# Gathering the cross attention's heads: three banks in place of two, and another place in the steps

### What is the reference?

```python
q = x @ Wq + bq                      # 128 x 256, 16 heads of 16
k, v = projections of the context    # 12544 x 256
p = exp(q_h @ k_h.T - max)           # per head: 128 x 12544
o_h = (p @ v_h) / sum(p)             # numerator / denominator
x = x + heads(o) @ Wo + bo
```

### What was edited?

The gather is split in two functions. Denominators go to banks 0 and 1 by turns, numerators to bank 2. The first group needs the end of the maxima's reductions, as before. From the third group on the denominators wait for the reciprocal two groups back (it has read the bank); from the second on the numerators wait for the multiplication of the group before. A table says after which unit of the last head each product is issued; `-1` is the step of units 194 and 195, `9` that of 204 and 205. Before, the first four gathers stood after steps 3, 5, 7 and 9. VectorE's reciprocal now waits for the denominators alone.

```diff
+GATHER_AT = {-1: (("den", 0), ("num", 0)), 1: (("den", 1),), 3: (("num", 1), ("den", 2)), 5: (("den", 3),),
+             7: (("num", 2),), 9: (("num", 3),)}
...
-            def gather_heads(n):
+            def gather_dens(n):
                 lo, hi = HEAD_GROUPS[n]
                 pe.wait_ge(c_ev, hi)
-                if n == 0:
+                if n < 2:
                     pe.wait_ge(c_red, 2 * EXPS)
                 else:
+                    dve_s.wait(pe, f"den_inv{n - 2}")
+                pe_s.done(nc.tensor.matmul(bank[:, n % 2, 0:(hi - lo) * T], part(const, CONST_COLS, "den_four"),
+                                           o_part[:, lo:hi, :], start=True, stop=True), f"dens{n}")
+
+            def gather_nums(n):
+                lo, hi = HEAD_GROUPS[n]
+                if n >= 1:
                     dve_s.wait(pe, f"oT4_{n - 1}")
-                width = (hi - lo) * T
-                moving = o_part[:, lo:hi, :]
-                nc.tensor.matmul(bank[:, 1, 0:width], part(const, CONST_COLS, "den_four"), moving, start=True, stop=True)
-                pe_s.done(nc.tensor.matmul(bank[:, 0, 0:width], part(const, CONST_COLS, "sum_four"), moving,
-                                           start=True, stop=True), f"heads{n}")
+                pe_s.done(nc.tensor.matmul(bank[:, 2, 0:(hi - lo) * T], part(const, CONST_COLS, "sum_four"),
+                                           o_part[:, lo:hi, :], start=True, stop=True), f"nums{n}")
...
-                if gathered < len(HEAD_GROUPS) - 1 and exps[0] >= EU * (H - 1) + 2 + 2 * gathered:
-                    gather_heads(gathered)
-                    gathered += 1
+                for what, n in GATHER_AT.get(exps[0] - EU * (H - 1), ()):
+                    (gather_dens if what == "den" else gather_nums)(n)
             for e in waiting:
                 weigh(e)
-            for n in range(gathered, len(HEAD_GROUPS)):
-                gather_heads(n)
+            gather_dens(len(HEAD_GROUPS) - 1)
+            gather_nums(len(HEAD_GROUPS) - 1)
...
-                pe_s.wait(dve, f"heads{n}")
-                link(V.reciprocal(den_inv[:, 0:width], bank[:, 1, 0:width]))
+                pe_s.wait(dve, f"dens{n}")
+                done(V.reciprocal(den_inv[:, 0:width], bank[:, n % 2, 0:width]), f"den_inv{n}")
+                pe_s.wait(dve, f"nums{n}")
...
-                    ins = V.tensor_tensor(oT4[:, at:at + count, :], near(bank[:, 0, 0:width]),
+                    ins = V.tensor_tensor(oT4[:, at:at + count, :], near(bank[:, 2, 0:width]),
```

More of the change, by code:

```diff
@@ L185 @@
 kv1 num_den gated1_t proj1 xn3_t gates expand0 expand1 contract0 expand2 contract1 expand3 contract2 expand4
-contract3 contract4 xn4_t q4 q4_first q4_stack heads0 heads1 heads2 heads3 heads4 proj4 xn5_t xr_t gated5 qkv5 ff5 rot_t scores5_0 scores5_1 scores5_2
+contract3 contract4 xn4_t q4 q4_first q4_stack dens0 nums0 dens1 nums1 dens2 dens3 nums2 nums3 dens4 nums4 proj4 xn5_t xr_t gated5 qkv5 ff5 rot_t scores5_0 scores5_1 scores5_2
 scores5_3 y5 y5_t proj5 xn6_t p6 h6 q6 out6"""
@@ L198 @@
 kv_blocks var_att gated1 gT x2 var3 xn3 xT3 g_neg hid0 hid1 mixed0 hid2 mixed1 hid3 mixed2 hid4 mixed3 x3 var4
-xn4 xT4 q4_parts q_first oT4_0 oT4_1 oT4_2 oT4_3 oT4_4 x5 var5 xn5 xT5 ss5 xr xrT rot k_blocks5 scoreT0 scoreT1 scoreT2
+xn4 xT4 q4_parts q_first den_inv0 oT4_0 den_inv1 oT4_1 den_inv2 oT4_2 den_inv3 oT4_3 den_inv4 oT4_4 x5 var5 xn5 xT5 ss5 xr xrT rot k_blocks5 scoreT0 scoreT1 scoreT2
 scoreT3 gn_var y5n yT x5b var6 xn6 xT6 pT qT2 x6"""
@@ L1035, in _ @@
             turn_maxima(0)
-            waiting, gathered = [], 0
+            waiting = []
             for exps, turns in step_plan():
```

### What did one profiled run look like?

The page is one execution under the profiler, slowest core; times in us unless marked ns, Lnnn a source line. Parts: engine busy times, 40 slices in busy tenths (PEclk is TensorE's granted clock), DMA queues, the critical chain, the costliest instruction groups (busy, mean ns, idle before and its releaser), DMA issues. The chain is left out here.

```text
span 959.0 us, 20842 instructions
## 1 busy us (share of the span) xinstructions
PE 830.4 (87%) x8310; PEld 660.1 (69%) x8310; DVE 647.3 (67%) x1226; ACT 535.6 (56%) x921; POOL 109.6 (11%) x125
## 2 busy tenths in 40 slices
PE   3999999999999999649749679999999999988656
PEld 3888878878788787439439447777777777765354
DVE  3656668878788788853144478888988878844341
ACT  2778787777878878612011026766767666662100
POOL 1322222222222222000010000000000000000010
PEclk9999999999999999879559659999999999995666
DMA  3366535745556445448590636877888978300000
GB/s 102 117 173 175 162 108 149 200 115 164 159 151 172 131 117 144 79 121 342 93 230 27 141 93 152 171 169 190 174 169 170 187 169 174 135 2 1 1 1 5
DMA packets 87061, 127.91 MB, mean 133 GB/s; under 512 B 12010, under 2 KB 76524, under 8 KB 86190
## 3 DMA queue, kind: packets, MB, share of 16 engines
q1 hardware_dynamic: 86964, 126.58, 52.4%
HBM read 86.97 MB, written 39.57 MB: 132 GB/s over the span
## 5 line engine op out<-in xcount | busy, mean ns | idle before, releaser
L1780 DVE TENSOR_REDUCE unit_max<-bank 128x1 f32<-128x512 f32 (+1 forms) x390 | 238.3, 655 | 43.0 <-PE bank L973 40.4
L1316 ACT ACTIVATE prob<-bank 128x1024 f32<-128x1024 f32 (+1 forms) x208 | 192.3, 973 | 105.2 <-PE bank L997 105.0
L665 PE MATMUL bank<-hc_high,w_high 128*128 128x256 f32 x392 | 116.5, 297 | 8.6 <-POOL hc_low L1371 8.4
L1013 PE MATMUL bank<-prob,vals 128*32 128x128 f32 x3136 | 120.7, 297 | 0.0
L973 PE MATMUL bank<-k_stack,q_stack 49*128 49x512 f32 (+1 forms) x416 | 107.6, 515 | 13.9 <-DVE unit_max L1780 8.0
L997 PEld LDWEIGHTS bank<-q_stack,k_stack 49*128 49x128 f32 x1568 | 106.4, 194 | 18.0 <-ACT q_stack L1308 7.6
L665 PE MATMUL bank<-hc_low,w_high 128*128 128x256 f32 x392 | 112.1, 286 | 0.0
L665 PE MATMUL bank<-hc_high,w_low 128*128 128x256 f32 x392 | 111.7, 285 | 0.0
L997 PE MATMUL bank<-q_stack,k_stack 49*128 49x128 f32 x1568 | 106.5, 273 | 4.5 <-ACT q_stack L1308 3.6
L1013 PEld LDWEIGHTS bank<-prob,vals 128*32 128x32 f32 x3136 | 89.7, 118 | 24.9 <-issue 20.5
L1483 DVE SCALAR_TENSOR_TENSOR normed<-bank,b_centered,rstd_wide 128x256 f32<-128x256 f32 x196 | 85.4, 478 | 26.2 <-ACT rstd_wide L1183 26.2
(11 more groups left out here) (305 smaller groups left out, 1260.0 us busy)
## 6 DMA issues: line engine op xcount, KB each, us to landing
k_stack<-k_scratch SPq DMA_DIRECT2D x288, 96.0 KB, 4.4
vals<-v_scratch SPq DMA_DIRECT2D x16, 833.0 KB, 5.6
v_scratch<-vst SPq DMA_DIRECT2D x12, 1088.0 KB, 9.4
hc_raw<-in_ctx_t SPq DMA_DIRECT2D x49, 256.0 KB, 3.1
k_scratch<-k_high SPq DMA_DIRECT2D x49, 256.0 KB, 3.4
k_scratch<-k_low SPq DMA_DIRECT2D x49, 256.0 KB, 3.6
k_stack<-k_scratch SPq DMA_DIRECT2D x96, 104.0 KB, 3.7
w_ffn<-in_l SPq DMA_DIRECT2D x4, 1920.0 KB, 16.2
```

Source lines behind the costliest of these rows:

```text
L665: last = nc.tensor.matmul(out_ap, lhs, rhs, start=(n == 0), stop=(n == len(pairs) - 1))
L1013: last = nc.tensor.matmul(bank[at:at + 32, SUM_BANK, 0:T], vals[:, s % NKB, col:col + 32], prob[:, e % NPB, half, t * T:(t + 1) * T], star ...
L1316: A(prob[:, e % NPB, :, 0:width], bank[:, at:at + 2, 0:width], ACT.Exp).then_inc(c_exp, 1)
L1780: V.tensor_reduce(unit_max[:, s % 2, u, half:half + 1], bank[:, at[half], 0:width], AX_X, ALU.max, negate=True).then_inc(c_red, 1)
```

### What were the times without the change?

| What | Value |
|---|---|
| median of 3 runs | 957.62 us (954.54 to 970.72) |
| profiled execution | 960.78 us, span 959.0 us |
| TensorE / VectorE / ScalarE busy, whole span | 87% / 67% / 56% |
| VectorE's last reduction for a maximum ends | 845.9 us |
| output projection starts | 888.45 us |
| TensorE granted clock, 850 to 860 us | 1.00 |
| TensorE granted clock, 860 to 865, 865 to 870 us | 0.74, 0.84 |
| TensorE granted clock, 870 to 885 us | 0.50 |

### What was predicted before the run?

TensorE's own work at full clock was to bound the last head: 21.1 us from 850.98, then 2.6, start the projection at about 874.7, 13.7 us sooner; with 1 us given back and 1 us taken, 944 us, 80% range 939 to 949.

### What happened to the run time?

Faster: a run takes 1.5% less time than it did.

| What | Before | After |
|---|---|---|
| median | 964.17 us (4 runs, 954.54 to 974.66) | 941.41 us (4 runs, 941.17 to 942.02) |
| profiled span | 959.0 us | 939.5 us |
| first scores of unit 194 | 848.72 us | 846.32 us |
| first product of the output projection | 888.45 us | 871.26 us |
| the stretch between these two | 39.73 us | 24.94 us |

The ratio is 0.9848, 95% interval 0.9819 to 0.9876: a gain of 1.2 to 1.8%. The ratio compares undisturbed executions with each other, so it lies nearer to 1 than the quotient of the two medians.

The account below looks back on a forecast made before the run.

Parts of the forecast that it names:

- The main cause: In the last head, TensorE's waits for VectorE's reciprocal and multiplication (2.41 us idle in one) should nearly all go.
- TensorE's own work as the new bound: In the last head, VectorE's 16 us from about 852 end near 870, just fitting under TensorE's work to 872.1.
- The sum: TensorE's last-head work at full clock from 850.98: scores 6.2, weighing 7.0, gather products 7.9, together 21.1 us.
- The last group's tail: Before the output projection, the last group's copy, products, reciprocal and multiply take 2.6 us again, or a little less.
- 1 us given back for hand-offs: In the last head, 1 us was added to the time because TensorE and VectorE are nearly tied.
- The projection at the higher clock: The output projection after the last head was to run at a higher clock, saving 1 us.
- The feared case: Clock at 0.50 throughout the last head: 21.1 us become 42, projection near 896, kernel 965 us; slower by over 2%: 0.03.
- The chances: For the whole kernel: faster by over 2% 0.12, within 2% 0.85, slower by over 2% 0.03.

### Why was the prediction right in its mechanism, and which step of it failed?

- **The main cause.** Before, each group of heads passed through one chain: two products into two fixed banks, reciprocal, multiplication, and only then the next two products. TensorE had no more to do in between than one step of scores and weighing, so it stood 2.4 us in two of the gathers and 0.8 us in a third, and the granted clock fell to 0.50 from 870 to 885 us. The change lets the next denominators be made while VectorE still works, and starts earlier. The waits for VectorE between the gathers, 5.6 us, went to none, and the clock stayed at 1.00 to 870 us. The stretch of the last head, from the scores of unit 194 to the first product of the output projection, fell from 39.73 to 24.94 us, and this is the gain: 14.8 us, against 957.62 × (1 - 0.9848) = 14.6 us by the ratio.
- **How much was the chain and how much the clock.** With the order and banks of before, and otherwise useless products for TensorE to make while it waited, the clock stayed at 1.00 and the stretch took 33.57 us: holding the clock alone gave 6.2 us, and the other 8.6 came only with the shorter chain. That kernel was at 0.994 of before (0.9923 to 0.9957). The prediction named both and did not part them. The page "TensorE: Matmul & The Clock Gate" of the Trainium skill, section "What's actually happening", says that "the default state is throttled, and activity releases the throttle"; this run agrees, since the added products held the clock at 1.00 where it had been 0.50. Counted by TensorE's own time in the stretch, the clock's part is larger: TensorE was busy for 31.34 us before and 22.91 after the change, 8.4 us less for the same products, and idle for 8.39 and 2.03 us. The counts differ because, with the chain as it was, part of what the clock saved went into longer waiting: 4.8 us idle and 6.0 in the added products, against 8.39 us idle before.
- **Why the chain was long.** The reciprocal of 512 columns takes 3.36 us, 6.6 ns a column; a multiplication of 256 columns takes 0.44 us (0.88 for two), 1.7 ns a column. So 3.36 of the 4.24 us of VectorE's work on a group are the reciprocal. The page "VectorE: DVE Perf Modes" of the Trainium skill, section "First, the fixed hardware budget", describes it as an iterative division with a repeat count of 8; the trace fits that, as a column of it takes 3.8 times as long as one of a multiplication, but no run here shows the repeat count.
- **Banks or places.** The new banks at the places of before gave a stretch of 27.04 us (ratio 0.9867), the old banks at spread places 29.25 us (0.9861), both together 24.94 us. The new banks alone left 0.7 us of waits of the gathers for VectorE, the spread places alone 3.7 of the 5.6 us. The two gains, 12.7 and 10.5 us, do not add up, because each alone already holds the clock at 1.00, which can be gained only once: TensorE's busy time fell from 31.34 to 23.61 and 23.06 us, and with both to 22.91. That either is needed beside the other rests on these stretches, one trace each; the ratios' intervals overlap.
- **TensorE's own work as the new bound: right.** The forecast was that TensorE's work at full clock would be the bound after the change and VectorE's 16 us would just fit. TensorE was busy 5.00 us of each 5 from 850 to 865 us. VectorE's chain ran from 849.75 to 867.77 us with one wait of 1.79 us, and then stood 2.06 us for the last group.
- **The sum: about 1 us too long.** From the first gather to the end of the last weighing 21.1 us were forecast; it took 20.27 us (848.59 to 866.93 + 1.93 = 868.86). Counted from the start of each group of products to the start of the next, scores took 5.9 us for 6.2 forecast, weighing 6.7 for 7.0, and the products of the gathers 7.6 for 7.9. Consecutive groups overlap: a group of scores is shown at 1.11 us, and the next group starts 1.04 us after it began. And two of the fourteen units of weighing are short, with 4 matmuls where the others have 16. The last group's tail was put at 2.6 us and took 2.40 (871.26 - 868.86), the reciprocal running beside the second product.
- **The step that failed: 1 us given back for hand-offs.** The ground given was that the two engines are nearly tied. They were not: between the first gather and the last weighing TensorE never waited for VectorE, so this term measured 0 us, while VectorE waited 1.79 us in between and 2.06 us ahead of the last group. The forecast's own figures said so too: VectorE's 16 us from 852 end at 868, which was written as near 870, against 872.1 for TensorE. With this term and the sum above, 24.7 us were forecast and 22.7 measured (871.26 - 848.59).
- **The projection at the higher clock: right in this trace.** Its products ended 3.42 us after their start before (888.45 to 888.89 + 2.98), at a granted clock of 0.68, and 2.51 us after the change (871.26 to 871.70 + 2.07), at 0.95: 0.9 us less for the 1 us forecast. But it does not follow from a clock held through the gathers: in the three other kernels, which also had 1.00 there, the projection ran at 0.59 to 0.70 and took 3.35 us (old banks, spread places), 3.60 (added products) and 3.94 (new banks, old places). So part of this may be luck. The remainder of the span behind the projection's start was shorter by 2.3 us in all; the other kernels, with remainders of 70.2 to 70.6 us for 70.55 before, do not show that either. How much of it is the change's is open.
- **The total.** 944 us with a range of 939 to 949 was forecast, 941.41 us measured. The feared case, a clock that falls all the same and a kernel of 965 us, did not come: the clock stayed at 1.00 from 845 to 870 us.
- **The chances: they left the way open.** 0.85 stood on a change within 2%, and a gain of 1.5% lies there. But that band holds no change and a small loss as well, while the forecast's own sum, 13.6 us or 1.4%, was a gain, and the measured one (1.2 to 1.8%) is clear of its uncertainty: "within 2%" must not be read as no change.

### What carries over to other kernels?

Where two engines pass one buffer back and forth, lay their durations in a row: if one engine's share (4.2 us on VectorE here) is longer than what the other has to do meanwhile (2.2 us of scores and weighing), look for a way to let them overlap. Here separate banks, so that one engine's next input is ready when it is done, took the waits from 5.6 to 0.7 us; a second step between hand-overs left 0 and 0.23 us at the two gathers that had it. Each by itself gave most of the gain (12.7 and 10.5 of 14.8 us), since each held the clock; whether one more bank or the finer waits alone would do was not tried. On TensorE a short wait can cost more than its length: 5.6 us of waits were bound up with 6.2 us of lower clock, so price the work behind a wait at both clock levels.

### What did the runs show that was not expected?

A stand of the same length cost the clock in one kernel and not in another. Before, TensorE stood 2.41 us and the clock was 0.74 in the five microseconds around it (860 to 865 us), its next product of 512 columns (two matmuls) taking 1.81 us where 1.12 is shown at full clock. With the old banks at spread places it stood 2.48 us, and the products behind it ran at full clock:

```profile
865.00:870.00 5.00, 2.52 (x40) 1.47 (x33) 3.15 (x4) 1.36 (x2) 0.00 (x0) 1.00 0.00 0
870.00:875.00 5.00, 3.09 (x66) 2.32 (x64) 4.00 (x4) 1.58 (x3) 0.00 (x0) 1.00 0.01 2
```

The first line is the stretch that holds this stand (TensorE busy 2.52 of 5 us), the second the one behind it, both at 1.00. What decides between the two cases was not tried.
